# Centre products and taps by batch element, and blocks placed by ScalarE, in the preparation of a long convolution

## The chip, the cores and the metric

The kernel runs on one core of one Trainium2 chip. The metric is the device time of one execution in microseconds (us), the median of several runs. The engines are TensorE (PE; PEld is its weight load), VectorE (DVE), ScalarE (ACT), GpSimd (POOL) and SyncE (SP, which here only issues transfers). All data are float32.

## What is computed

The reference is a decoder of two layers on two sequences of 1024 tokens with 256 features: a long convolution ("Hyena"), cross attention, a slot mixer, axis attention, cross attention again, and a mixture of experts, each followed by a residual sum and a layer norm. The change lies in the start of the first of them. In the reference's names, for `x` as (batch, feature, time):

```
u = w_in @ x + b_in                      # 256 -> 768 features
up = pad(u, 1 on both sides in time)
u = conv_w[:,0]*up[:-2] + conv_w[:,1]*up[1:-1] + conv_w[:,2]*up[2:] + conv_b
v, g0, g1 = u[0:256], u[256:512], u[512:768]      # then two gated long convolutions
```

The long filters come from a small network with a sine, times an exponential decay, plus a bias.

## The kernel before

`build` calls one function per stage; `hyena_prepare` is the first and `hyena_convolve` the second. In each, every engine has its own list of instructions, in the order written, and waits by hand on semaphores.

`hyena_prepare` makes the filters and the 768 features. The features are split into C = 6 chunks of 128 (one per partition). For each chunk c:

- TensorE's `project(c)` (L550) multiplies the weights with the transposed input, in four groups g of 512 tokens: groups 0 and 1 are batch element 0, groups 2 and 3 batch element 1. Each goes to one of PSUM banks 0 to 3.
- ScalarE's `bias(c)` (L604) adds `b_in` and writes a group into `padded`, a buffer for two chunks. Then one instruction over both batch elements, 2048 elements a partition (L638), makes `taps`: the centre product of the three, with `conv_b`. It is also a buffer for two chunks.
- VectorE's `tap(c)` (L653) adds the left and the right product to `taps`, in two instructions of 2048 elements (L658), of which the second waits for the first.
- TensorE's `turn(c)` (L562) transposes `taps` in sixteen 128x128 blocks, four to each of PSUM banks 4 to 7 (index j; j = 0, 1 are batch element 0, j = 2, 3 batch element 1).
- The banks are placed in `V` with one copy each: j = 0, 1 by VectorE (L662, L666), j = 2, 3 by ScalarE (L613, L617). TensorE must wait for the placement of chunk c - 1 before it writes a bank anew.

TensorE's order is `project(c + 1)`, then `turn(c)`. VectorE's is `tap(c + 1)`, then `place(c)`, then a part of the preparation of the convolution: after c = 0 `start_evens`, `mix_evens` and `even_sums` (L424 to L450, L437), after c = 1 and c = 3 a `split` (L459 to L479), after c = 2 another `even_sums`. ScalarE's is `bias(c)`, the centre product, for c = 1 `scale_evens` (L403) and for c = 2 `scale_odds` (L416), then `place(c - 1)`. ScalarE's `scale_evens` first waits for all eight blocks of the filter, to which GpSimd adds a bias by one instruction of 512 elements each (L546). `start_evens` on VectorE waits for `scale_evens`.

In `hyena_convolve` TensorE's first work is `forward` (L757 to L760): complex products, of which each adds one to `spectra`. ScalarE copies the results (L805), and the first instruction of VectorE, an `even_sums` (L437), waits for `spectra` at 2.

Of the kernel before, what the change touches and what calls it, by code (L numbers as in the profile page):

```python
# [22 lines left out]
ALU = mybir.AluOpType  # L23
ACT = mybir.ActivationFunctionType
AX = mybir.AxisListType

B, L, D = 2, 1024, 256
# [4 lines left out]
GROUPS = TILES // 4  # L32
# [52 lines left out]
def new_semaphore(nc, m, name):  # L85

    m.semaphores.append(nc.alloc_semaphore(name))
    return m.semaphores[-1]
# [141 lines left out]
def col(m, name, j=0, rows=P):  # L230
    at = COLS[name][0] + j
    return m.cols[0:rows, at:at + 1]
# [253 lines left out]
def hyena_prepare(nc, d, m):  # L486
# [5 lines left out]
    C = 3 * D // P  # L492
# [6 lines left out]
    with ExitStack() as scope:  # L499
        sem = lambda n: new_semaphore(nc, m, f"pj_{n}")  # L500
        sb = lambda n, shape: scope.enter_context(nc.sbuf_tensor(f"pj_{n}", shape, F32))
        W, padded, taps = sb("w", [P, KD, 3 * D]), sb("padded", [P, 2, B, L + 2]), sb("taps", [P, 2, B, L])
# [5 lines left out]
        loaded, xt_loaded, pads, eps_set = sem("loaded"), [sem(f"xt{g}") for g in range(GROUPS)], sem("pads"), sem("eps")  # L508
        product, biased, centre, tapped, turned = (sem(n) for n in (
            "product", "biased", "centre", "tapped", "turned"))  # L510
        placed = [sem(f"placed{b}") for b in range(B)]
        placing = lambda c, j: (m.V[:, c // 2, 4 * (j % 2):4 * (j % 2) + 4, (j // 2) * D + (c % 2) * P:(j // 2) * D + (c % 2 + 1) * P],
                                m.PS[:, 4 + j, :].rearrange("p (a c) -> p a c", a=4))
        first_loaded = sem("first_loaded")
# [4 lines left out]
        with nc.Block(no_gpsimd_drain=True) as block:  # L519
# [28 lines left out]
            @block.tensor  # L548
            def _(t):
                def project(c):  # L550
                    for g in range(GROUPS):
                        n = GROUPS * c + g
                        if c == 0:
                            t.wait_ge(xt_loaded[g], 16)
                        if n >= 4:
                            t.wait_ge(biased, n - 3)
                        for k in range(KD):
                            ins = t.matmul(m.PS[:, n % 4, :], W[:, k, c * P:(c + 1) * P],  # L558
                                           m.XT[:, k, g * BANK:(g + 1) * BANK], start=k == 0, stop=k == KD - 1)
                        ins.then_inc(product, 1)  # L560

                def turn(c):  # L562
                    t.wait_ge(tapped, 2 * c + 2)
                    for j in range(4):
                        n = 4 * c + j
                        if n >= 4:
                            t.wait_ge(placed[j // 2], 2 * c - 1 + j % 2)
                        else:
                            t.wait_ge(filtered, 5 + j)
                        for i in range(4):  # L570
                            at = (4 * (j % 2) + i) * P
                            ins = t.transpose(m.PS[:, 4 + j, i * P:(i + 1) * P],
                                              taps[:, c % 2, j // 2, at:at + P], m.ident[:, :])
                        ins.then_inc(turned, 1)

                t.wait_ge(mlp_loaded, 48)
                for g in range(2):
                    t.matmul(m.PS[0:64, 4 + g, :], w1[:, :], pe[:, g * BANK:(g + 1) * BANK],
                             start=True, stop=True).then_inc(hidden, 1)
                t.wait_ge(first_loaded, 16)  # L580
                project(0)
                t.wait_ge(loaded, 32)
                t.wait_ge(sined, 1)
                t.wait_ge(one, 1)
                t.wait_ge(out_loaded, 48)
                for a in range(BLOCKS):
                    if a >= 4:
                        t.wait_ge(filtered, a - 3)
                    t.matmul(m.PS[:, 4 + a % 4, :], sine[:, a * P:(a + 1) * P], w2[:, :],
                             start=True, stop=True).then_inc(drawn, 1)  # L590
                for c in range(C):
                    if c + 1 < C:
                        project(c + 1)
                    turn(c)

            @block.scalar
            def _(a):
                def decays(first):
                    for i in range(first, first + 4):
                        if i >= 4:  # L600
                            a.wait_ge(filtered, i - 3)
                        a.activation(decay[:, i % 4, :], rate[:, :], ACT.Exp, scale=negt[:, i:i + 1]).then_inc(decayed, 1)

                def bias(c):  # L604
                    for g in range(GROUPS):
                        a.wait_ge(product, GROUPS * c + g + 1)
                        if c >= 2 and g == 0:
                            a.wait_ge(tapped, 2 * c - 2)
                        at = 1 + BANK * (g % 2)
                        a.activation(padded[:, c % 2, g // 2, at:at + BANK], m.PS[:, (GROUPS * c + g) % 4, :],  # L610
                                     ACT.Identity, bias=col(m, "b_in", c)).then_inc(biased, 1)

                def place(c):  # L613
                    for j in (2, 3):
                        a.wait_ge(turned, 4 * c + j + 1)
                        dst, src = placing(c, j)
                        a.activation(dst, src, ACT.Identity).then_inc(placed[1], 1)  # L617

                a.dma_start(pe[:, :], d["peT"]).then_inc(mlp_loaded, 16)
                a.dma_start(w1[:, :], d["hy_w1T"]).then_inc(mlp_loaded, 16)  # L620
                a.dma_start(m.cols[:, :], d["cols"]).then_inc(mlp_loaded, 16)
                a.dma_start(rate[:, :], rows_of(d["hy_decay"])).then_inc(rate_loaded, 16)
                a.dma_start(negt[:, :], d["negt"]).then_inc(rate_loaded, 16)
                a.wait_ge(rate_loaded, 32)
                a.activation(rate[:, :], rate[:, :], ACT.Exp).then_inc(rated, 1)
                a.wait_ge(rated, 1)
                decays(0)
                a.wait_ge(reduced, 1)
                a.activation(sine[0:64, :], arg[:, :], ACT.Sin).then_inc(sined, 1)
                a.wait_ge(loaded, 32)  # L630
                for c in range(C):
                    bias(c)
                    if c == 0:
                        decays(4)
                    a.wait_ge(biased, GROUPS * c + GROUPS)
                    if c >= 2:
                        a.wait_ge(turned, 4 * (c - 1))
                    a.activation(taps[:, c % 2, :, :], padded[:, c % 2, :, 1:L + 1], ACT.Identity,  # L638
                                 bias=col(m, "conv_b", c), scale=col(m, "conv_w", 3 * c + 1)).then_inc(centre, 1)
                    if c == 1:  # L640
                        a.wait_ge(cv.h_ready, BLOCKS)
                        scale_evens(a, m, cv, 0)
                    if c == 2:
                        scale_odds(a, m, cv, 0)
                    if c >= 1:
                        place(c - 1)
                place(C - 1)

            @block.vector
            def _(v):  # L650
                dve = Steps(v, step)

                def tap(c):  # L653
                    v.wait_ge(centre, c + 1)
                    for n, j in enumerate((0, 2)):
                        if n:
                            v.wait_ge(tapped, 2 * c + 1)
                        v.scalar_tensor_tensor(taps[:, c % 2, :, :], padded[:, c % 2, :, j:j + L],  # L658
                                               col(m, "conv_w", 3 * c + j), taps[:, c % 2, :, :],
                                               ALU.mult, ALU.add).then_inc(tapped, 1)  # L660

                def place(c):  # L662
                    for j in (0, 1):
                        v.wait_ge(turned, 4 * c + j + 1)
                        dst, src = placing(c, j)
                        v.tensor_copy(dst, src).then_inc(placed[0], 1)  # L666

                v.memset(sine[64:65, :], 1.0).then_inc(one, 1)
                v.wait_ge(hidden, 2)
# [17 lines left out]
                for c in range(C):  # L687
                    if c + 1 < C:
                        tap(c + 1)
                    place(c)  # L690

                    if c == 0:
                        start_evens(v, m, cv, 0)
                        mix_evens(v, m, cv, 0)
                        even_sums(v, m, cv, 0)
                    if c == 1:
                        split(v, m, cv, 0)
                    if c == 2:
                        even_sums(v, m, cv, 1)
                    if c == 3:  # L700
                        split(v, m, cv, 1)

# [1873 lines left out]
```

## Time and profile before

| | us |
|---|---|
| median of three runs | 920.36 |
| the three runs | 919.7, 920.36, 926.63 |
| the profiled execution | 920.65 |
| its span in the profile | 918.9 |

Over the span TensorE is busy 82%, VectorE 68%, ScalarE 41% and GpSimd 33%. The stage that is changed takes the first 87 us of the span; the shares of the whole say little about it. The rows further down come from the same execution. "Idle" in brackets is the time in which the engine did nothing just before the instruction, and what ended it. Instructions on one engine overlap by some hundredths of a microsecond, so the cost of one in a queue is read from the start of one to the start of the next.

### The profile page before, as it was taken

How to read it: one execution, taken by the hardware profiler on the slowest of the kernel's cores; microseconds unless marked ns; L12 is line 12 of the kernel's file. 1: busy time of each engine (PE TensorE's matmuls, PEld its weight loads, DVE VectorE, ACT ScalarE, POOL GpSimd, SP SyncE). 2: the span in 40 equal slices, each digit the busy share in tenths (PEclk: the TensorE clock that was granted, in tenths of full speed). 3: DMA queues.
4: the chain of work that ended last, by engine and by line, in shares of the span. 5: the costliest groups of instructions: out<-in, count | busy, mean ns of one | idle time of the engine just before them, and what ended most of it. 6: DMA issues, size and time to landing. Idle time of an engine off the chain costs nothing. (4 is left out here: it accounts for less than half of the span.)

```text
span 918.9 us, 12045 instructions
## 1 busy us (share of the span) xinstructions
PE 752.6 (82%) x3180; PEld 512.1 (56%) x3180; DVE 628.9 (68%) x1514; ACT 375.7 (41%) x867; POOL 305.1 (33%) x279
## 2 busy tenths in 40 slices
PE   6976969816992886786599687898999999999993
PEld 2543424302430674553355466655888888888882
DVE  4896599998989658583769858664653335655556
ACT  4764320201020345622401253412566666666665
POOL 0500012200320400030015710067777747255554
PEclk9997989966997799897999899899999999999997
DMA  8000000000020115100099709423788768788876
GB/s 301 1 1 17 1 0 1 0 0 0 0 92 0 35 32 168 52 1 0 1 321 409 293 7 385 202 82 118 242 256 266 237 181 265 217 223 251 239 234 201
DMA packets 79002, 122.50 MB, mean 133 GB/s; under 512 B 13112, under 2 KB 63352, under 8 KB 77658
## 3 DMA queue, kind: packets, MB, share of 16 engines
q1 hardware_dynamic: 46450, 75.40, 24.6%
q0 software_dynamic: 9216, 25.18, 8.8%
q10 hardware_dynamic: 23272, 21.15, 6.7%
q8 instruction: 30, 0.49, 0.2%
q14 instruction: 34, 0.28, 0.1%
HBM read 64.81 MB, written 56.89 MB: 132 GB/s over the span
## 5 line engine op out<-in xcount | busy, mean ns | idle before, releaser
L2108 PE MATMUL PS<-EW,ex_xgT 128*128 x632 | 164.1, 382 | 0.7 <-ACT ex_xgT L2179 0.7
L2396 DVE TENSOR_TENSOR IV<-IV,PS 128x128 f32<-128x128 f32 x158 | 45.5, 288 | 119.9 <-ACT IV L2185 118.0
L1955 POOL DMA_INDIRECT sorted<-X,ex_row x96 | 97.9, 1020 | 76.3 <-DVE ex_row L2273 47.3
L2108 PEld LDWEIGHTS PS<-EW,ex_xgT 128*128 128x128 f32 x632 | 108.7, 192 | 9.3 <-issue 0.9
L2121 PE MATMUL PS<-EW,IV 128*128 x316 | 94.1, 380 | 0.3 <-DVE IV L2402 0.3
L2179 ACT ACTIVATE ex_xgT<-PS 128x256 f32<-128x256 f32 x158 | 60.7, 384 | 74.6 <-ACT zeros L2191 70.6
L1963 POOL DMA_INDIRECT IV<-sorted,ex_row x64 | 61.8, 966 | 51.4 <-DMA sorted<-zeros 34.9
L2191 ACT ACTIVATE zeros<-PS 128x256 f32<-128x256 f32 x158 | 60.7, 384 | 25.3 <-PE PS L2121 24.5
L2121 PEld LDWEIGHTS PS<-EW,IV 128*128 128x128 f32 x316 | 59.8, 190 | 9.0 <-issue 0.8
L2093 PE MATMUL PS<-ident,ex_xg 128*128 128x128 f32 x316 | 60.6, 274 | 4.0 <-DMA ex_xg<-sorted 3.9
L437 POOL TENSOR_TENSOR X<-cv_sums 128x1024 f32<-128x1024 f32 x4 | 9.4, 2357 | 163.5 <-PE PS L760 148.7
L2093 PEld LDWEIGHTS PS<-ident,ex_xg 128*128 128x128 f32 x316 | 44.6, 142 | 20.4 <-issue 4.5
L2402 DVE COPY IV<-PS 128x128 f32<-128x128 f32 x158 | 45.3, 286 | 10.8 <-PE PS L2115 10.0
L812 ACT ACTIVATE cv_z<-PS 128x512 f32<-128x512 f32 x16 | 8.7, 594 | 91.5 <-PE PS L760 82.9
L2185 ACT ACTIVATE IV<-PS 128x128 f32<-128x128 f32 x158 | 43.8, 278 | 5.0 <-PE PS L2108 5.0
L249 PE MATMUL PS<-FW,ident 128*128 128x512 f32 x12 | 11.1, 1081 | 41.3 <-DVE cv_sums L450 24.4
L558 PE MATMUL PS<-XT,pj_w 128*128 128x512 f32 x96 | 44.9, 623 | 0.0
L331 PE MATMUL PS<-ident,X 128*128 128x128 f32 x152 | 23.1, 282 | 26.2 <-DVE X L309 14.1
L2115 PE MATMUL PS<-ident,IV 128*128 128x128 f32 x158 | 43.1, 273 | 0.0
L285 DVE TENSOR_TENSOR X<-PS,X 128x512 f32<-128x512 f32 x40 | 27.2, 680 | 22.7 <-PE PS L988 9.5
L1963 POOL DMA_INDIRECT FW<-sorted,ex_row x32 | 30.9, 966 | 27.0 <-DMA sorted<-zeros 18.4
L331 PEld LDWEIGHTS PS<-ident,X 128*128 128x128 f32 x152 | 17.0, 144 | 34.5 <-DVE X L309 33.8
(419 smaller groups left out, 1629.7 us busy)
## 6 DMA issues: line engine op xcount, KB each, us to landing
ex_xg<-sorted SPq DMA_DIRECT2D x158, 128.0 KB, 3.6
sorted<-zeros ACTq DMA_DIRECT2D x158, 128.0 KB
sorted<-zeros SPq DMA_DIRECT2D x1, 12800.0 KB, 54.5
EW<-in_experts SPq DMA_DIRECT2D x8, 1536.0 KB, 22.0
sorted<-zeros SPq DMA_DIRECT2D x1, 8192.0 KB, 26.8
XT<-in_xT SPq DMA_DIRECT2D x4, 512.0 KB, 8.5
X<-in_x SPq DMA_DIRECT2D x4, 512.0 KB, 6.1
FW<-in_forward SPq DMA_DIRECT2D x1, 1536.0 KB, 12.6
```

The lines of the kernel that those rows point to most:

```text
L558: ins = t.matmul(m.PS[:, n % 4, :], W[:, k, c * P:(c + 1) * P], m.XT[:, k, g * BANK:(g + 1) * BANK], start=k == 0, stop=k == KD - 1)
L1955: pool.indirect_dma_start(m.sorted[b][:, :], bass.IndirectOffsetOnAxis(ap=row[:, i, k:k + 1], axis=0), m.X[:, i, :], None).then_inc(spread ...
L1963: pool.indirect_dma_start(yg(n), None, m.sorted[b][:, :], bass.IndirectOffsetOnAxis(ap=row[:, i, k:k + 1], axis=0)).then_inc(fetched[n % G ...
L2093: ins = t.transpose(m.PS[:, XB + j % 2, k * P:(k + 1) * P], XG[:, j % RING, k * P:(k + 1) * P], m.ident[:, :])
L2108: ins = t.matmul(m.PS[:, GB + j % 2, 0:D], XGT[:, j % 2, k, :], weights_of(j, k * D), start=k == 0, stop=k == KD - 1)
L2115: t.transpose(m.PS[:, TB + j % 2, 0:P], HG[:, j % 2, :], m.ident[:, :]).then_inc(h_turned, 1)
L2121: t.matmul(m.PS[:, DB + j % 2, 0:D], HGT[:, j % 2, :], weights_of(j, 2 * D), start=True, stop=True).then_inc(downed, 1)
L2179: a.activation(XGT[:, j % 2, :, :], m.PS[:, j % 2, 0:KD * P].rearrange("p (k t) -> p k t", k=KD), ACT.Copy).then_inc(x_ready, 1)
L2185: a.activation(SG[:, j % 2, :], m.PS[:, 2 + j % 2, 0:P], ACT.Silu).then_inc(silued, 1)
L2191: a.activation(Y[:, j % STORES, :], m.PS[:, 6 + j % 2, 0:D], ACT.Copy).then_inc(y_ready, 1)
L2396: v.tensor_tensor(HG[:, j % 2, :], SG[:, j % 2, :], m.PS[:, 2 + j % 2, P:2 * P], ALU.mult).then_inc(h_ready, 1)
L2402: v.tensor_copy(HGT[:, j % 2, :], m.PS[:, 4 + j % 2, 0:P]).then_inc(hT_ready, 1)
```

## The change

The centre product and the two taps of a chunk are each split into one instruction for each batch element (1024 elements). On ScalarE the order within a chunk becomes: bias of groups 0 and 1, centre product of batch element 0, bias of groups 2 and 3, centre product of batch element 1 (for chunk 0 both biases come first, then the last four decays, then the two centre products). VectorE takes the taps of batch element 0 as soon as its centre product is there. TensorE waits for the taps of batch element 0 before j = 0 and for those of batch element 1 before j = 2. ScalarE places all four banks of chunks 0 to 4. For the last chunk ScalarE places j = 2, 3, and VectorE j = 0, 1, after all its other work of the stage. The waits that protect the double buffers are given by batch element too.

```diff
-                    t.wait_ge(tapped, 2 * c + 2)
                     for j in range(4):
                         n = 4 * c + j
+                        if j % 2 == 0:
+                            t.wait_ge(tapped, 4 * c + j + 2)
                         if n >= 4:
-                            t.wait_ge(placed[j // 2], 2 * c - 1 + j % 2)
+                            t.wait_ge(placed, n - 3)
...
-                def bias(c):
-                    for g in range(GROUPS):
+                def bias(c, b):
+                    if c >= 2:
+                        a.wait_ge(tapped, 4 * (c - 2) + 2 * b + 2)
+                    for g in (2 * b, 2 * b + 1):
                         a.wait_ge(product, GROUPS * c + g + 1)
-                        if c >= 2 and g == 0:
-                            a.wait_ge(tapped, 2 * c - 2)
...
+                def centre_tap(c, b):
+                    a.wait_ge(biased, GROUPS * c + 2 * b + 2)
+                    if c >= 2:
+                        a.wait_ge(turned, 4 * (c - 2) + 2 * b + 2)
+                    a.activation(taps[:, c % 2, b, :], padded[:, c % 2, b, 1:L + 1], ACT.Identity,
+                                 bias=col(m, "conv_b", c), scale=col(m, "conv_w", 3 * c + 1)).then_inc(centre, 1)
...
                 def place(c):
-                    for j in (2, 3):
+                    for j in range(4) if c < C - 1 else (2, 3):
...
                 for c in range(C):
-                    bias(c)
                     if c == 0:
+                        bias(0, 0)
+                        bias(0, 1)
                         decays(4)
-                    a.wait_ge(biased, GROUPS * c + GROUPS)
-                    if c >= 2:
-                        a.wait_ge(turned, 4 * (c - 1))
-                    a.activation(taps[:, c % 2, :, :], padded[:, c % 2, :, 1:L + 1], ACT.Identity,
-                                 bias=col(m, "conv_b", c), scale=col(m, "conv_w", 3 * c + 1)).then_inc(centre, 1)
+                        centre_tap(0, 0)
+                        centre_tap(0, 1)
+                    else:
+                        for b in range(B):
+                            bias(c, b)
+                            centre_tap(c, b)
...
                 def tap(c):
-                    v.wait_ge(centre, c + 1)
-                    for n, j in enumerate((0, 2)):
-                        if n:
-                            v.wait_ge(tapped, 2 * c + 1)
-                        v.scalar_tensor_tensor(taps[:, c % 2, :, :], padded[:, c % 2, :, j:j + L],
-                                               col(m, "conv_w", 3 * c + j), taps[:, c % 2, :, :],
-                                               ALU.mult, ALU.add).then_inc(tapped, 1)
-
-                def place(c):
+                    for b in range(B):
+                        v.wait_ge(centre, 2 * c + b + 1)
+                        for n, j in enumerate((0, 2)):
+                            if n:
+                                v.wait_ge(tapped, 4 * c + 2 * b + 1)
+                            v.scalar_tensor_tensor(taps[:, c % 2, b, :], padded[:, c % 2, b, j:j + L],
+                                                   col(m, "conv_w", 3 * c + j), taps[:, c % 2, b, :],
+                                                   ALU.mult, ALU.add).then_inc(tapped, 1)
+
+                def place_last():
                     for j in (0, 1):
-                        v.wait_ge(turned, 4 * c + j + 1)
-                        dst, src = placing(c, j)
-                        v.tensor_copy(dst, src).then_inc(placed[0], 1)
+                        v.wait_ge(turned, 4 * (C - 1) + j + 1)
+                        dst, src = placing(C - 1, j)
+                        v.tensor_copy(dst, src).then_inc(closed, 1)
...
                 for c in range(C):
                     if c + 1 < C:
                         tap(c + 1)
-                    place(c)
...
+                place_last()
```

## Rows read from the trace of the kernel before

**Rows 1.** The waits from 28 to 87 us: total us, times, longest.

```profile
PEld PS L572 <- DVE pj_taps L658: 13.9, 4, 6.8
PE PS L572 <- DVE V L666: 11.6, 3, 6.6
```

**Rows 2.** The timeline of VectorE (start us, length us, instruction, [idle before]).

```profile
13.57 3.72 DVE L677 SCALAR_TENSOR_TENSOR pj_arg<-pj_sine,pj_arg 64x1024 f32<-64x1024 f32 x3
...
30.58 3.24 DVE L658 SCALAR_TENSOR_TENSOR pj_taps<-pj_padded,cols,pj_taps 128x2048 f32<-128x2048 f32 x1
37.08 4.74 DVE L658 SCALAR_TENSOR_TENSOR pj_taps<-pj_padded,cols,pj_taps 128x2048 f32<-128x2048 f32 x2 [3.26 <-ACT pj_taps L638]
41.73 1.28 DVE L666 COPY V<-PS 128x512 f32<-128x512 f32 x2
42.93 1.28 DVE L424 TENSOR_TENSOR cv_sums<-X,cv_sums 128x512 f32<-128x512 f32 x2
...
47.80 4.73 DVE L658 SCALAR_TENSOR_TENSOR pj_taps<-pj_padded,cols,pj_taps 128x2048 f32<-128x2048 f32 x2
...
59.90 4.73 DVE L658 SCALAR_TENSOR_TENSOR pj_taps<-pj_padded,cols,pj_taps 128x2048 f32<-128x2048 f32 x2
...
66.88 4.73 DVE L658 SCALAR_TENSOR_TENSOR pj_taps<-pj_padded,cols,pj_taps 128x2048 f32<-128x2048 f32 x2
...
77.17 4.74 DVE L658 SCALAR_TENSOR_TENSOR pj_taps<-pj_padded,cols,pj_taps 128x2048 f32<-128x2048 f32 x2 [0.65 <-ACT pj_taps L638]
```

**Rows 3.** The timeline of GpSimd: the bias additions to the filter, in short stretches.

```profile
22.19 1.27 POOL L546 TENSOR_TENSOR X<-X,pj_shift 128x512 f32<-128x512 f32 x1 [21.15 <-DVE X L683]
...
28.36 6.60 POOL L546 TENSOR_TENSOR X<-X,pj_shift 128x512 f32<-128x512 f32 x2
31.63 4.57 POOL L546 TENSOR_TENSOR X<-X,pj_shift 128x512 f32<-128x512 f32 x2
```

**Rows 4.** The timeline of TensorE: two projections and the last transposes.

```profile
35.77 7.03 PE L558 MATMUL PS<-XT,pj_w 128*128 128x512 f32 x16
...
44.44 7.03 PE L558 MATMUL PS<-XT,pj_w 128*128 128x512 f32 x16
...
82.65 3.65 PE L572 MATMUL PS<-ident,pj_taps 128*128 128x128 f32 x16 [6.62 <-DVE V L666]
```

**Rows 5.** The timeline of ScalarE: centre product, placements, a bias, the last placement.

```profile
34.95 2.10 ACT L638 ACTIVATE pj_taps<-pj_padded,cols 128x2048 f32<-128x2048 f32 x1
...
38.51 1.06 ACT L617 ACTIVATE V<-PS 128x512 f32<-128x512 f32 x2
...
42.84 0.69 ACT L610 ACTIVATE pj_padded<-PS,cols 128x512 f32<-128x512 f32 x1 [1.03 <-PE PS L558]
...
86.33 0.60 ACT L617 ACTIVATE V<-PS 128x512 f32<-128x512 f32 x1 [0.26 <-PE PS L572]
```

**Rows 6.** The timeline of the convolution: first products, and a later restart of TensorE.

```profile
87.45 2.04 PE L757 MATMUL PS<-cv_t,FW 128*128 128x512 f32 x2 [1.15 <-PEq L519]
...
92.95 1.08 ACT L805 ACTIVATE cv_hs<-PS 128x512 f32<-128x512 f32 x2 [3.50 <-PE PS L760]
...
96.46 1.22 DVE L437 TENSOR_TENSOR cv_t<-cv_sums 128x1024 f32<-128x1024 f32 x1 [11.14 <-PE PS L760]
...
219.25 2.08 PE L757 MATMUL PS<-X,FW 128*128 128x512 f32 x2 [5.01 <-DVE X L479]
```

**Rows 7.** TensorE by half microseconds: stretch, length, busy (instructions), granted clock, DMA.

```profile
80.50:81.00 0.50, 0.00 (x0) 0.84 0.00 0
91.00:91.50 0.50, 0.50 (x3) 0.92 0.00 0
224.00:224.50 0.50, 0.50 (x2) 0.80 0.00 0
456.00:456.50 0.50, 0.50 (x4) 0.81 0.00 0
```

**Rows 8.** The timeline of TensorE ahead of the fall at 456 us.

```profile
454.66 0.63 PE L331 MATMUL PS<-ident,X 128*128 128x128 f32 x4 [1.74 <-ACT X L315]
```

More of the change, by code:

```diff
@@ L510, in hyena_prepare @@
             "product", "biased", "centre", "tapped", "turned"))
-        placed = [sem(f"placed{b}") for b in range(B)]
+        placed, closed = sem("placed"), sem("closed")
         placing = lambda c, j: (m.V[:, c // 2, 4 * (j % 2):4 * (j % 2) + 4, (j // 2) * D + (c % 2) * P:(j // 2) * D + (c % 2 + 1) * P],
@@ L611, in bias @@
                                      ACT.Identity, bias=col(m, "b_in", c)).then_inc(biased, 1)
+                def centre_tap(c, b):
[4 more added lines that the diff above has]
+                                 bias=col(m, "conv_b", c), scale=col(m, "conv_w", 3 * c + 1)).then_inc(centre, 1)
                 def place(c):
-                    for j in (2, 3):
+                    for j in range(4) if c < C - 1 else (2, 3):
                         a.wait_ge(turned, 4 * c + j + 1)
                         dst, src = placing(c, j)
-                        a.activation(dst, src, ACT.Identity).then_inc(placed[1], 1)
+                        a.activation(dst, src, ACT.Identity).then_inc(placed, 1)
                 a.dma_start(pe[:, :], d["peT"]).then_inc(mlp_loaded, 16)
```

## Prediction

> **What bounds the kernel now.** The page came first, then the stretch that the diff touches: `hyena_prepare`, from 28 to 87 us, and the first products of `hyena_convolve` behind it. There the waits were grouped [rows 1], and the timeline of each engine was read. The chain that ended last is followed back only to much later work, so in this stage the limit has to be found from the waits. TensorE waits for VectorE: 13.9 us for taps and 11.6 us for VectorE's placement [rows 1]. VectorE itself hardly waits: in the order of its work it is idle for 3.26 us ahead of the taps of chunk 1 and for 0.65 us ahead of those of chunk 5, each time for the centre product of ScalarE [rows 2]. So VectorE sets the time from 37 to 82 us. TensorE's own round is shorter: from one projection to the next, projection plus transposes, 44.44 - 35.77 = 8.67 us [rows 4]. VectorE's rounds, from taps to taps, are 10.72, 12.10, 6.98 and 10.29 us (differences of the starts in rows 2). At the end, transposes of chunk 5 start only at 82.65, as VectorE's queue holds the placement of chunk 4 behind the taps that end at 81.91 [rows 2, 4].
>
> **What is taken from VectorE.** Two placements a chunk leave it for chunks 0 to 4. One pair costs 42.93 - 41.73 = 1.20 us in the queue [rows 2]. Four pairs stand ahead of the taps of chunk 5: 4.80 us. The fifth pair stands between these taps and the last transposes and is counted below. The last chunk's own pair stays, beside ScalarE's.
>
> **What the split of the taps adds.** Twelve instructions of 2048 elements become 24 of 1024. A pair of 2048 takes 41.73 - 37.08 = 4.65 us until the next instruction starts; the second waits for the first [rows 2]. For 1024 elements the nearest row is three dependent ones in 3.72 us, 1.24 each [rows 2] (on 64 partitions, the free size is the same). I take 1.25 for a dependent step and 1.14 for one that follows without a wait, half of the 2.26 that the second one of 2048 takes (4.65 less 2.39). So a chunk is 2 x (1.25 + 1.14) = 4.78 us: +0.13. The lower bound is nothing added, the upper 4 x 1.25 = 5.0, +0.35 a chunk, 1.8 us over five. I take +0.13, since the rows lie within a few hundredths of it: 4 x 0.13 = 0.52 ahead of chunk 5 and 0.12 in it.
>
> **What the split of the centre gives.** The centre of batch 0 no longer waits for the last two groups of the projection. Of the first wait of 3.26 us one would expect most to go. But the additions of GpSimd (L546) come into it. One alone takes 1.27 us (22.19), yet the two from 31.63 take 4.57, so the first of them 3.3 [rows 3]. It ran while the second tap (30.58, 3.24 us, against 2.37 for one of the pair at 37.08) ran, and the tap was longer too [rows 2, 3]. They take turns: the addition that began at 28.36 was over at about 31.65, the tap ended at 33.82, the next addition 1.14 later. So work with data costs 2.14 us per 2048 tap and 1.14 per addition, one after another. Before, one tap pair met one and a half additions and two more ran in VectorE's idle time for nothing. In the new kernel there are four short taps of 1.07, and as there is no idle time behind them, three whole additions fall between: 28.40 + 4 x 1.07 + 3 x 1.14 = 36.1, and the taps of chunk 1 start at 36.05 instead of 37.08. The saving is 1.03 us, not 3.26. The Trainium skill, in "SBUF — State Buffer", "SBUF: two separate sides", calls the shared ports of VectorE and GpSimd an exclusive lock held for a whole instruction; by that rule, the trace agrees, and the gain here is 1.03 us, where by free sharing it would be about 3. The wait ahead of chunk 5 (0.65 us) goes entirely: its first centre is ready at about 68.7 and the second at 72.1 (below), and VectorE wants them at 71.2 and 73.6.
>
> **VectorE's new times.** Taps of chunk 1: 36.05. Chunk 2: 47.80 - 1.03 - 1.20 + 0.13 = 45.70. Chunk 3: 59.90 - 2.10 - 1.07 = 56.73. Chunk 4: 66.88 - 4.24 = 62.64. Chunk 5: 77.17 - 4.24 - 1.07 - 0.65 = 71.2. They end 4.86 us later, at 76.05.
>
> **Is anything else late then?** TensorE: its first transposes have their second half at 36.1 (the last tap of chunk 0), so projection 2 starts at 37.05 instead of 35.77; with rounds of 8.67 the projections 3, 4 and 5 start at 45.7, 54.4 and 63.1, and chunk 4's transposes at 69.9. The product of the last group reaches ScalarE 42.84 - 35.77 = 7.07 us after a start [rows 4, 5]. Chunk 5: 70.1. ScalarE: bias 0.69, a centre of 1024 between 0.69 and 2.10, by a straight line 1.16, place 0.53, half of a queued pair's 1.06 [rows 5]. The second centre of chunk 5 is ready at 70.1 + 0.7 + 1.2 = 72.0; this hides under the first half of the taps. Chunk 2's is ready at 37.05 + 7.07 + 1.9 = 46.0, wanted at 48.1; here the cover is 2 us, and uncovered it would cost what exceeds them. The ten added placements (5.3 us) and ten added centre starts lie in ScalarE's waits for products: a round needs 4 x 0.69 + 2 x 1.2 + 4 x 0.53 = 7.3 us of 8.67. Behind the placement waits the next chunk's bias, and TensorE for the banks; they have a round of slack, except that bank 4 of chunk 5 comes free at 72.6, ahead of its taps at 73.6. POOL and SP issue nothing else; no DMA is moved.
>
> **The end.** The first half of chunk 5's transposes runs after 73.6, in the shadow of the second half of the taps. The other half starts at 76.05 instead of 82.65: 6.6 us (5.86 of VectorE's queue and 0.74 for the pair of chunk 4's placements that no longer stands in it). Half of the transposes is gone from the tail. All took 86.33 - 82.65 = 3.68 us to ScalarE's last placement, at half clock; the two blocks gone are 1.7 us of them [rows 4, 5]. Sum 6.6 + 1.7 = 8.3 us at unchanged clock; the stage ends at 78.6 instead of 86.93. It is carried on whole: the next thing on VectorE waits for the second product of the convolution (96.46 [rows 6]), and its weights have landed long before.
>
> **The clock.** It fell from 2.4 to 1.2 GHz near 80.6 and rose near 91.0 [rows 7]. The first product needed 92.95 - 87.45 = 5.50 us, the second 96.46 - 92.95 = 3.51: the fall costs 2.0 us there [rows 6]. In the new kernel TensorE is idle for 1.9 us (71.7, where chunk 4's transposes end, to 73.6), then about 1.4 and 1.3, in place of one gap of 6.62 [rows 4]. Does it hold? At 456 us it fell right after a stretch of short transposes, one batch of them (0.63 us) behind a gap of 1.74 us [rows 7, 8], which is much like the stretch here. I think a fall the likelier; then nothing is won in the product. How long it lasts: 3.55 us from the first matmul at 87.45, but nearly 5.0 from that at 219.25 [rows 6, 7], so a restart that falls badly costs (5.0 - 3.55)/2 = 0.7 more. If the last transposes still run at full clock, 0.9 us is won. The two about cancel. The Trainium skill ("TensorE: Matmul & The Clock Gate", "Part 4: PE-mode transpose") says that transposes do not count as activity; by it the clock falls here surely. The row at 456 speaks for it, while no row here proves it.
>
> **Forecast.** The profiled run took 920.65 us, 0.3 above the median of 920.36. 920.65 - 8.3 = 912.35; I say 912.3. Its own range is 910.5 (last transposes fast, upper luck with restarts) to 915 (bad restarts at two or three places further on, and the taps at their upper bound).
>
> **Rivals.**
> - The clock holds through the seam. For: no gap longer than 2 us is left. Against: the row at 456. Another 0.9 for the transposes and 2.0 for the product: 909.4. Chance 0.20.
> - GpSimd gets no turn while the taps run. Then the taps of two chunks end at 37.9, and three additions (3.8 us) follow, to 41.7. ScalarE's scaling waits for them, VectorE's `start_evens` for it (0.5), at 42.3 instead of 40.8, and ScalarE's queue behind it makes the next centre late by 0.4 more: 1.9 us, 914.2. Against: the additions do get turns now. Chance 0.07.
> - ScalarE becomes the bound: if nothing overlaps, and with the odd scaling of 2.2 us, a round is 4 x 0.69 + 2 x 1.16 + 4 x 0.59 + 2.2 = 9.6, against 8.67. Over four rounds 3.7 us: 916.0. It decides once a placement takes over 0.9 us; they take 0.59. Chance 0.10.
> - Slower than before: everything shifts by 8.3 us, and each restart further on can be a long one, 0.7 us each. Twelve of them on the path, all on the bad side, would cost 8.4 us: 920.8. It starts to decide at twelve. The rows show both lengths in this kernel, so luck should fall both ways. Chance 0.03.
>
> **How the numbers follow.** The forecast holds 0.60. The range for eight in ten runs from 908.8 (the clock holds) to 916.0 (ScalarE binds). About 1%, 9.2 us, is what a measurement of this kernel can tell from no change; 8.3 us lies just within. Faster by more: the clock that holds (0.20) and the lucky end of the forecast (0.10), 0.30. Slower by more than 1%: 0.01. Within: 0.69.
>
> **What would show it.** Taps of chunk 1 should start near 36.0 and additions of 3 us lie beside the first four; taps of chunk 5 near 71.2, with no wait for a centre; TensorE's wait on VectorE's placement gone; the last ScalarE placement ending at 77.6 to 78.6; the convolution's first product taking 5.5 (clock fell) or 3.5 us. The forecast is wrong if a 1024 tap costs over 1.3 us, if a wait for ScalarE turns up in the middle chunks, or if the shift at 97 us isn't the shift at the end.

## Result, and the profile after

The changed kernel takes 910.42 us (median of four runs, 909.26 to 911.67), the kernel before 920.15 in the same comparison: ratio 0.988, 95% interval 0.985 to 0.992. The forecast was 912.3, with a range of 908.8 to 916.0. The measured gain of 9.7 us is more than the 8.3 forecast, but it is not the change's own size: further comparisons below put the same kernel at 0.989 and 0.993, and up to the last placement of the stage it gains 7.0 us in each of three profiles of it.

To compare profiles, times in the stage are counted from the start of VectorE's last filter product (L683 before, L694 after). It starts at 27.36 us before and at 26.74 after; over all profiles it varies from 25.6 to 27.9, with the first loads, and also between profiles of one kernel (26.2 to 27.8 for the new one), so it isn't counted.

VectorE's timeline after the change (start us, length us, instruction); these rows answer to [rows 2]:

```profile
26.74 0.69 DVE L694 TENSOR_TENSOR X<-PS,cv_t 128x512 f32<-128x512 f32 x1 [0.17 <-PE PS L590]
27.35 13.20 DVE L669 SCALAR_TENSOR_TENSOR pj_taps<-pj_padded,cols,pj_taps 128x1024 f32<-128x1024 f32 x8
40.47 1.29 DVE L424 TENSOR_TENSOR cv_sums<-X,cv_sums 128x512 f32<-128x512 f32 x2
...
45.34 5.12 DVE L669 SCALAR_TENSOR_TENSOR pj_taps<-pj_padded,cols,pj_taps 128x1024 f32<-128x1024 f32 x4
50.37 2.49 DVE L459 SCALAR_TENSOR_TENSOR cv_sums<-X,cv_sums 128x512 f32<-128x512 f32 x4
...
71.56 5.11 DVE L669 SCALAR_TENSOR_TENSOR pj_taps<-pj_padded,cols,pj_taps 128x1024 f32<-128x1024 f32 x4
76.59 1.28 DVE L677 COPY V<-PS 128x512 f32<-128x512 f32 x2
```

No row of the taps has an idle time: both waits for a centre product are gone. A chunk's four taps take 50.37 - 45.34 = 5.03 us in the queue. GpSimd's last three additions, which answer to [rows 3], each last 2.3 us instead of 1.27:

```profile
27.72 2.27 POOL L546 TENSOR_TENSOR X<-X,pj_shift 128x512 f32<-128x512 f32 x1
...
29.95 2.26 POOL L546 TENSOR_TENSOR X<-X,pj_shift 128x512 f32<-128x512 f32 x1
...
32.17 2.26 POOL L546 TENSOR_TENSOR X<-X,pj_shift 128x512 f32<-128x512 f32 x1
```

The taps beside them (the first three rows) last 2.2 to 2.3 us instead of 1.28 (the fourth row, a tap without an addition beside it):

```profile
28.90 2.18 DVE L669 SCALAR_TENSOR_TENSOR pj_taps<-pj_padded,cols,pj_taps 128x1024 f32<-128x1024 f32 x1
...
31.00 2.29 DVE L669 SCALAR_TENSOR_TENSOR pj_taps<-pj_padded,cols,pj_taps 128x1024 f32<-128x1024 f32 x1
...
33.33 2.19 DVE L669 SCALAR_TENSOR_TENSOR pj_taps<-pj_padded,cols,pj_taps 128x1024 f32<-128x1024 f32 x1
...
49.17 1.28 DVE L669 SCALAR_TENSOR_TENSOR pj_taps<-pj_padded,cols,pj_taps 128x1024 f32<-128x1024 f32 x1
```

The waits from 28 to 80 us, against [rows 1]: TensorE waits for taps only, and no longer for VectorE's placements.

```profile
PEld PS L573 <- DVE pj_taps L669: 6.4, 4, 2.9
PE PS L573 <- DVE pj_taps L669: 5.4, 4, 2.7
```

The end of the stage and the start of the convolution, all engines taken from their timelines, against [rows 4, 5, 6]:

```profile
69.60 1.91 PE L573 MATMUL PS<-ident,pj_taps 128*128 128x128 f32 x16
74.21 1.09 PE L573 MATMUL PS<-ident,pj_taps 128*128 128x128 f32 x8 [2.70 <-DVE pj_taps L669]
76.72 1.97 PE L573 MATMUL PS<-ident,pj_taps 128*128 128x128 f32 x8 [1.42 <-DVE pj_taps L669]
79.84 2.04 PE L767 MATMUL PS<-cv_t,FW 128*128 128x512 f32 x2 [1.15 <-PEq L519]
...
78.73 0.60 ACT L625 ACTIVATE V<-PS 128x512 f32<-128x512 f32 x1 [0.26 <-PE PS L573]
...
85.27 1.08 ACT L815 ACTIVATE cv_hs<-PS 128x512 f32<-128x512 f32 x2 [3.42 <-PE PS L770]
...
88.78 1.23 DVE L437 TENSOR_TENSOR cv_t<-cv_sums 128x1024 f32<-128x1024 f32 x1 [10.91 <-PE PS L770]
```

Half of chunk 5's transposes now runs at 74.21, the other half at 76.72, at half clock (1.97 us against 1.09). From the last filter product, the last placement ends 52.6 us on instead of 59.6, and VectorE's first sum comes at 62.04 instead of 69.10: 7.06 us. Granted clock by half microseconds, against [rows 7]: it fell near 76.5 and rose near 83.3.

```profile
76.00:76.50 0.50, 0.00 (x0) 0.99 0.00 0
83.00:83.50 0.50, 0.50 (x2) 0.69 0.00 0
```

### The profile page after: what moved, and what is told of

Same layout as the page of the kernel before. It is cut to its first block and busy times, and to the rows that moved or that the text cites. A ratio compares the mean times of both kernels' runs of the same rounds, so it can differ in the third digit from the quotient of the medians.

```text
span 907.5 us, 12077 instructions
## 1 busy us (share of the span) xinstructions
PE 750.6 (83%) x3180; PEld 509.5 (56%) x3180; DVE 628.6 (69%) x1516; ACT 381.6 (42%) x883; POOL 304.2 (34%) x279
## 5 line engine op out<-in xcount | busy, mean ns | idle before, releaser
L437 POOL TENSOR_TENSOR X<-cv_sums 128x1024 f32<-128x1024 f32 x4 | 9.4, 2355 | 157.9 <-PE PS L770 143.1
```

## Experiments

All ratios are to the kernel before in the same comparison. "First sum" is VectorE's L437 of the convolution, counted from the last filter product; before 69.10, after 62.04. It also holds what TensorE's clock does to the first products. The end of the last placement, counted in the same way (before 59.57, after 52.59), lies ahead of those products, and the last transposes run at the low clock in both kernels and in the two with one part of the change alone.

**The placements alone.** The kernel before with this:

```diff
-                    for j in (2, 3):
+                    for j in range(4) if c < C - 1 else (2, 3):
...
                     if c + 1 < C:
                         tap(c + 1)
-                    place(c)
...
+                place_last()
```

> The kernel before with the placements alone moved to ScalarE; centre products and taps stay whole. Theory (VectorE's queue sets the stage): four placement pairs (4.8 us) and the 0.65 us idle leave the queue ahead of the taps of chunk 5, which start at about 71.7; the last transposes start near 76.4 and all four banks follow, so the stage ends near 80.7 instead of 86.9, and the time is about 914.4. Rival (ScalarE becomes the bound, or the placements were hidden anyway): VectorE gets new idle time for centre products and the stage ends at 84 or later, time 918 or more.

Measured 915.75 us, ratio 0.993 (0.990 to 0.996). First sum 63.73. VectorE's timeline (first two rows), TensorE's and ScalarE's (last two rows):

```profile
64.00 4.74 DVE L658 SCALAR_TENSOR_TENSOR pj_taps<-pj_padded,cols,pj_taps 128x2048 f32<-128x2048 f32 x2 [0.46 <-ACT pj_taps L638]
...
74.18 4.74 DVE L658 SCALAR_TENSOR_TENSOR pj_taps<-pj_padded,cols,pj_taps 128x2048 f32<-128x2048 f32 x2 [1.73 <-ACT pj_taps L638]
...
62.46 1.97 PE L572 MATMUL PS<-ident,pj_taps 128*128 128x128 f32 x16 [1.36 <-DVE pj_taps L658]
...
78.98 3.67 PE L572 MATMUL PS<-ident,pj_taps 128*128 128x128 f32 x16 [5.93 <-DVE pj_taps L658]
...
83.80 1.10 PE L755 MATMUL PS<-cv_t,FW 128*128 128x512 f32 x2 [1.15 <-PEq L519]
...
71.34 0.69 ACT L610 ACTIVATE pj_padded<-PS,cols 128x512 f32<-128x512 f32 x1 [1.03 <-PE PS L558]
...
82.69 0.60 ACT L617 ACTIVATE V<-PS 128x512 f32<-128x512 f32 x1 [0.26 <-PE PS L572]
```

The stage ends at 83.3, between the two expectations. The placements left the queue as said, but a part came back as waits for the whole centre product, 1.73 us ahead of chunk 5: chunk 3's transposes waited 1.36 us for whole taps, so projection 5 was late, its centre, and VectorE. I had worked with TensorE's round of 8.67 us and not followed this loop. It is not ScalarE's load that does it: ScalarE itself waits 1.03 us for the projection ahead of the last bias of chunk 5 (71.34). The last placement ends 56.0 us after the last filter product, 3.6 us earlier than before. The other 1.8 us of the 5.4 in the first sum come from the clock: it was up again before the first product (the last section has the rows), and from the first product's start to the first sum it took 91.02 - 83.80 = 7.22 us instead of 96.46 - 87.45 = 9.01.

**The split alone.** The new kernel with VectorE's `place` put back:

```diff
-                    for j in range(4) if c < C - 1 else (2, 3):
+                    for j in (2, 3):
...
                         tap(c + 1)
+                    place(c)
...
-                place_last()
```

> The new kernel with the placements as they were (VectorE j = 0, 1 of every chunk); only centre products and taps are by batch element. Theory: the taps of chunk 1 start 1.0 us earlier, the idle 0.65 us goes, five chunks cost 0.38 us more each, and the tail has half the transposes (1.7 us less): the stage ends near 85.4, time about 919. Rival (the split is what pays, because it lets TensorE and VectorE overlap): the stage ends near 82, time about 915.

Measured 919.19 us, ratio 0.996 (0.993 to 0.999). First sum 69.05, which is the kernel before (69.10). The last placement ends at 59.75, against 59.57. So a ratio can lie 0.4% below 1 where the stage gives nothing. TensorE's timeline shows its waits on the placements still there:

```profile
66.00 2.53 PE L573 MATMUL PS<-ident,pj_taps 128*128 128x128 f32 x16 [3.58 <-DVE V L677]
...
83.31 3.65 PE L573 MATMUL PS<-ident,pj_taps 128*128 128x128 f32 x16 [4.97 <-DVE V L677]
```

Its last transposes do not even profit from the halves, since all sixteen wait for VectorE's placement behind the last taps. That is a cost I had counted as a gain of 1.7 us for the split by itself; it needs the placements moved. In the first sum the parts give 5.4 and 0.05 us alone, 7.06 together. Up to the last placement, without the clock's share, they give 3.6 and -0.2 us alone and 7.0 together: half of the gain is there only when both are done.

**Three additions less on GpSimd.** Of the filter's bias, blocks 5 to 7 get only one column of 512:

```diff
-                    pool.tensor_tensor(H[:, i, :], H[:, i, :], shift[:, :], ALU.add).then_inc(cv.h_ready, 1)
+                    w = 2 * D if i < 5 else 1
+                    pool.tensor_tensor(H[:, i, 0:w], H[:, i, 0:w], shift[:, 0:w], ALU.add).then_inc(cv.h_ready, 1)
```

> The new kernel, with GpSimd's last three filter-bias additions (blocks 5, 6, 7) done on 1 of 512 columns only, so the filter's bias is missing in the others. Theory (VectorE and GpSimd take turns, one whole instruction each): the first four taps take 5.0 us instead of 8.1, then the taps of chunk 1 wait about 1 us for their second centre product, and the stage ends 2.4 us earlier than with all additions, near 76.9; time about 908.0. Rival (the additions do not hold the taps, or the later stage absorbs it): the time stays at 910.4.

VectorE's timeline:

```profile
27.32 7.88 DVE L670 SCALAR_TENSOR_TENSOR pj_taps<-pj_padded,cols,pj_taps 128x1024 f32<-128x1024 f32 x6
35.59 2.60 DVE L670 SCALAR_TENSOR_TENSOR pj_taps<-pj_padded,cols,pj_taps 128x1024 f32<-128x1024 f32 x2 [0.38 <-ACT pj_taps L619]
38.11 1.28 DVE L424 TENSOR_TENSOR cv_sums<-X,cv_sums 128x512 f32<-128x512 f32 x2
```

Six taps take 7.88 us, 1.3 each. The eight are done 11.39 us after the last filter product instead of 13.73: 2.34 us, close to the 2.4 expected for the stage; the wait among them is 0.38 us, not 1. The last placement ends 2.35 us earlier too (50.2 against 52.6). The first sum gained only 1.25 (60.79), because the clock stayed low for longer (first product 6.5 us). The time, 913.73 (ratio 0.990, 0.987 to 0.993) and not 908.0, doesn't show the gain; the stage does.

**Extra matmuls to hold the clock.** Three matmuls of 512 columns, read by nobody, around the first half of the last transposes; then the same with a fourth behind the last one.

```diff
                     for j in range(4):
                         n = 4 * c + j
+                        if c == C - 1 and j % 2 == 0:
+                            if j == 0:
+                                t.wait_ge(biased, GROUPS * C)
+                            for _ in range(FILL[j]):       # FILL = {0: 2, 2: 1}
+                                t.matmul(m.PS[:, 0, :], W[:, 0, 0:P], m.XT[:, 0, 0:BANK], start=True, stop=True)
```

> The new kernel with three extra matmuls of 512 columns (0.86 us each) in the idle stretches of TensorE around the first half of the last transposes; their result is read by nobody. Theory (the clock falls because TensorE is idle or does short transposes only): it now holds to the convolution, the last eight transposes take 1.1 instead of 2.0 us and the first product 3.5 instead of 5.4 us, together 2.8 us: time about 907.6. Rival (the clock falls anyway, or the product is not on the path): 910.4, or up to 911 if the extra matmuls are in the way.

> The new kernel with the three extra matmuls of the earlier filler kernel and a fourth behind the last transposes, while ScalarE places the last bank. Theory (in the earlier kernel the clock still fell at 77.8, since TensorE was idle for 1.2 us of the seam after a stretch with two more gaps): it now holds, the first product takes 3.5 us, and VectorE's first sum comes 59.1 us after its last filter product instead of 62.0; time about 907.5. Rival (a seam of half a microsecond and short transposes suffice for a fall): product 5.4 us and the sum at 61 us; time about 909.5.

With three, the last eight transposes ran at full clock (1.09 us), yet the first product still took 5.4 us: 910.83 us, ratio 0.987 (0.981 to 0.992), first sum 61.18. With four, TensorE's and VectorE's timelines show the clock held:

```profile
77.14 1.02 PE L603 MATMUL PS<-XT,pj_w 128*128 128x512 f32 x2
78.73 1.10 PE L775 MATMUL PS<-cv_t,FW 128*128 128x512 f32 x2 [0.57 <-PEq L520]
...
85.95 1.23 DVE L437 TENSOR_TENSOR cv_t<-cv_sums 128x1024 f32<-128x1024 f32 x1 [8.60 <-PE PS L778]
```

First sum 59.72, so 2.3 us won. But the time is 913.09, ratio 0.992 (0.988 to 0.995): nothing is left of it at the end; the new kernel itself has 911.06 in the same comparison. From the first sum to the end this profile takes 829.3 us, where those of the new kernel take 818.7 to 826.2, and TensorE is busy for 684.9 us there with the same instructions that take it 675.2 to 682.3 in those. This profile is of the slowest of the seven runs (916.99). The 2.3 us are real at 86 us and don't arrive. Whether holding the clock there makes later falls worse or this was chance isn't settled.

**The new kernel again.**

> The new kernel itself once more, beside the others on one chip. All theories: VectorE's first sum of the convolution 62.0 us after the start of its last filter product, as in the first profile. If the later part of the program is where the surplus over the stage's own gain came from, the distance from that sum to the end may differ from the first profile's by 1 to 3 us; if the surplus belongs to the change, it is the same within 0.5 us.

> The new kernel again, in five rounds, to place its gain over the kernel before more closely. The stage gives 7.1 us up to VectorE's first sum of the convolution. Theory A (what came on top is a matter of how the later restarts of the clock fall in single executions): the ratio moves towards 913.2 / 920.5, that is 0.992. Theory B (a steady surplus): it stays at 0.988 to 0.989.

Measured 911.06 us, ratio 0.989 (0.984 to 0.994), and 914.02 us, ratio 0.993 (0.990 to 0.996). Taps and placements stand within 0.02 us of the first profile in both. The first sum is at 62.03 in the one and at 63.16 in the other, where the clock stayed low for longer: the first product took 6.5 us (79.30 to 85.84) instead of 5.4. From the first sum to the end, the same instructions took 818.7, 822.3 and 826.2 us in the three profiles; the kernel before took 822.4 in its one. So single executions of one kernel differ by 7 us behind the stage, and the steady part of the gain is the stage's. The clock is part of that difference: TensorE is busy for 675.2, 676.0 and 682.3 us there. It doesn't explain the 3.6 us between the first two. The second, larger comparison gives 0.9926, which is what 7.1 us make (0.9923).

**The convolution held back.** Seven instructions on VectorE at the stage's end:

```diff
                 place_last()
+                v.wait_ge(sined, 1)
+                for _ in range(7):
+                    dve.chain(v.scalar_tensor_tensor(arg[:, :], arg[:, :], 0.5, arg[:, :], ALU.mult, ALU.add))
```

> The new kernel with seven idle-making instructions of 1.25 us on VectorE at the very end of the stage (on a buffer that nobody reads), so that the convolution starts about as late as in the kernel before. Theory A (only the stage's end matters): the time of the kernel before, ratio 0.998 to 1.002. Theory B (the change also helps later, apart from when the convolution starts): 2 to 3 us below the kernel before, ratio 0.997 or less.

Measured 919.31 us, ratio 0.998 (0.996 to 1.000), with the first sum at 70.30. The convolution's first product starts 86.38 - 25.88 = 60.50 us after the last filter product, 0.4 us later than before (60.09) and 7.4 later than in the new kernel (53.10). In the same comparison the time is 5.3 us above the new kernel's and 1.1 below that of the kernel before. This fits theory A: most of the gain comes through when the convolution starts. That 1 or 2 us come in another way is not excluded, as the first sum is 1.2 us later than before and the time still no longer.

**Improvements.** First, chunks 0 and 3 whole again; then the last three additions on VectorE; then both.

```diff
+                v.wait_ge(out_loaded, 48)
+                for i in range(ON_POOL, BLOCKS):      # ON_POOL = 5; GpSimd adds to blocks 0 to 4
+                    v.wait_ge(filtered, i + 1)
+                    v.tensor_tensor(H[:, i, :], H[:, i, :], shift[:, :], ALU.add).then_inc(cv.h_ready, 1)
                 v.wait_ge(pads, 2)
```

```diff
+                    if c not in SPLIT:          # SPLIT = (1, 2, 4, 5)
+                        v.wait_ge(centre, 2 * c + 2)
+                        for n, j in enumerate((0, 2)):
+                            if n:
+                                v.wait_ge(tapped, 4 * c + 2)
+                            v.scalar_tensor_tensor(taps[:, c % 2, :, :], padded[:, c % 2, :, j:j + L],
+                                                   col(m, "conv_w", 3 * c + j), taps[:, c % 2, :, :],
+                                                   ALU.mult, ALU.add).then_inc(tapped, 2)
```

> The new kernel with chunks 0 and 3 whole again (one centre product, two taps of 2048), the others by batch element. Theory (a split costs 0.38 us of VectorE's queue for each chunk, and chunks 0 and 3 gain nothing from it): the stage is 0.4 to 0.8 us shorter; time 0.5 to 1 us below the new kernel's. Rival (a whole centre product is late wherever it is used, as in the kernel with the placements alone): a wait of 1 us or more for ScalarE turns up ahead of the taps of chunk 3, and the time is up to 1 us above the new kernel's.

> The new kernel with the last three filter-bias additions on VectorE, ahead of its taps, instead of GpSimd. Theory (turns of whole instructions): three additions cost VectorE 1.8 us and about 0.4 for the last GpSimd addition still running, instead of 3.1 us of waiting, so the taps of chunk 1 start 8.1 - 5.0 - 2.2 = 0.9 us earlier against the last filter product and the stage ends 0.9 us earlier; time about 909.5. Rival (the extra work of VectorE weighs as much as the waits): no difference.

> The new kernel with chunks 0 and 3 whole and the last three filter-bias additions on VectorE. Theory (both savings are in VectorE's queue and add up, 0.55 and 1.0 us in the single profiles): the first sum comes 60.5 us after the last filter product instead of 62.0, the time is 1.5 us below the new kernel's. Rival (with fewer waits at the start, a whole centre or ScalarE is late later): 61 us or more, and no difference in time.

Chunks 0 and 3 whole: the last placement 0.74 us earlier, 913.43 us, ratio 0.990 (0.986 to 0.995); no wait for a centre product turns up. Additions on VectorE: 0.97 us earlier, 911.22 us, ratio 0.990 (0.988 to 0.993). The new kernel has 911.06 in the same comparison, so neither gain shows in the time, and the two times expected are not met. The rows of the additions and the taps behind them:

```profile
27.02 2.17 DVE L699 TENSOR_TENSOR X<-X,pj_shift 128x512 f32<-128x512 f32 x3
29.12 10.14 DVE L670 SCALAR_TENSOR_TENSOR pj_taps<-pj_padded,cols,pj_taps 128x1024 f32<-128x1024 f32 x8
```

Three additions in 2.1 us, and then eight taps without a collision. Both together: 909.98 us beside 914.02 for the new kernel in the same comparison, ratio to before 0.988 (0.985 to 0.991). The taps of chunk 5 start at 43.25 against 44.82, 1.57 us earlier, nearly the sum of the parts (0.71 and 0.97). In its profile the first sum came at 57.94, since there the clock held through the seam by itself:

```profile
72.71 1.09 PE L576 MATMUL PS<-ident,pj_taps 128*128 128x128 f32 x8 [1.82 <-DVE pj_taps L694]
75.22 1.09 PE L576 MATMUL PS<-ident,pj_taps 128*128 128x128 f32 x8 [1.43 <-DVE pj_taps L694]
77.52 1.10 PE L796 MATMUL PS<-cv_t,FW 128*128 128x512 f32 x2 [1.20 <-PEq L522]
```

The clock's holding can't be put down to these gaps. The kernel with chunks 0 and 3 whole has the same ones within 0.05 us, and there the clock had fallen by the second half of the transposes (1.93 us instead of 1.09):

```profile
73.07 1.10 PE L575 MATMUL PS<-ident,pj_taps 128*128 128x128 f32 x8 [1.82 <-DVE pj_taps L693]
75.59 1.93 PE L575 MATMUL PS<-ident,pj_taps 128*128 128x128 f32 x8 [1.42 <-DVE pj_taps L693]
78.67 2.05 PE L791 MATMUL PS<-cv_t,FW 128*128 128x512 f32 x2 [1.15 <-PEq L521]
```

The median of the kernel with both is 4.0 us below the new kernel's in one comparison, more than the 1.6 of the queue; the two intervals (0.985 to 0.991 and 0.990 to 0.996) overlap, so the difference in time isn't certain, and how often the clock holds in it is not known from one profile.

## Why the prediction held, and where it was off

- **Placements taken from VectorE (4.8 us).** Right; TensorE's wait on them is gone, and ScalarE never became the bound. A queued one costs ScalarE 0.5 us.
- **Taps of chunk 1 only 1.03 us earlier, for the additions' turns.** Right in mechanism and nearly in size: 35.44 - 26.74 = 8.70 us after the last filter product, against 37.08 - 27.36 = 9.72. Without three of the additions the eight taps are done 2.3 us earlier.
- **What the split adds.** This is the term that was mis-sized: 4.78 us a chunk foreseen, 5.03 measured. A tap of 1024 lasts 1.28 us, where my nearest row had 1.24, and its distance to the next is 1.31 when it waits and 1.20 when not. The nearest row had 64 partitions and a constant as its factor, the taps have 128 and read theirs from `cols`; which of these makes the difference is not shown. Over chunks 1 to 5 it is 5 x 0.25 = 1.25 us, and 8.3 - 1.25 = 7.05 is what was measured: 6.98 up to the last placement, 7.06 up to the first sum. My upper bound (5.0) was below the truth.
- **The wait ahead of chunk 5.** It went, as said. But it needs the split: with placements moved alone it grew to 1.73 us. The parts are not additive, and costing them one by one against the old order hid that.
- **The tail.** Half of the transposes did leave it, at half clock, as foreseen, and only because the placement moved too.
- **The clock.** It fell, as held likelier (the chance that it holds was 0.20), and the first product took 5.43 us in the first profile. Which way it goes is luck in part: of two kernels with the same gaps at the seam it fell in one and held in the other. "Bad restarts" exist: 6.5 us in the kernel with few additions, and a first sum 1.1 us later in another profile of the new kernel. The rule that transposes are no activity, which I let speak for a fall, does not hold for the transposes here (below).
- **The total.** 912.3 stood on a stage gain of 8.3; the stage gave 7.1, and the first four runs came out 2 to 3 us lower than that. All 14 runs of the new kernel have a median of 912.0. So the number is met partly by two errors that cancel: a tap priced too low, and comparisons of four runs that lay to the good side. That is luck. The chance of 0.30 for more than 1% has to be read in that light: 0.988 in one comparison, 0.993 in a larger one.
- **The rivals.** "The clock holds" happened in one other kernel's profile, not in the first of this one. "GpSimd gets no turn" and "ScalarE binds" are excluded by the rows above. That the rest of the program gives a gain back is real in size for single executions: 7.5 us between profiles of one kernel.

## What to carry to other kernels

Two parts of a change that feed one loop of engines (projection, bias, centre, taps, transposes, placement) should be costed together: up to the last placement, moving work off the bound engine paid 3.6 us alone, splitting paid nothing alone, and both paid 7.0. Splitting an instruction only pays where somebody waits for its first half; elsewhere it costs its overhead, here 0.38 us a chunk. And a gain of some microseconds in a program whose TensorE clock falls 13 to 20 times should be read at a mark just behind the changed stage, since the rest of the program alone varies by more.

## What the runs showed of the hardware

VectorE's taps, with two SBUF inputs, and GpSimd's additions slowed each other as if they took turns: beside each other, a tap of 1.28 us took 2.2 and an addition of 1.27 took 2.26, and a new tap and a new addition began only every 2.2 us. Here the additions were cheaper on the engine that they collide with (2.1 us for three) than the collisions were (four taps in 35.44 - 27.35 = 8.09 us instead of 5.03, so 3.1 us); that moved the taps of chunk 1 forward by 0.97 us.

Transposes can raise TensorE's clock. In the kernel with placements alone, TensorE idled from 73.1 to 79.0, then did only transposes, for 3.6 us at 0.5, and the clock was up at 83.3, before the first ordinary matmul (stretch, length, busy and instructions, granted clock, DMA share, GB/s):

```profile
79.00:82.60 3.60, 3.60 (x16) 0.50 0.00 0
83.00:83.50 0.50, 0.00 (x0) 0.72 0.00 0
83.80:85.00 1.20, 1.20 (x3) 1.00 0.26 31
```

Time alone doesn't do that: in the kernel with the convolution held back, TensorE was idle for eight microseconds at the low clock, and it stayed low. Transposes can also hold it: in the kernel with both improvements TensorE did nothing but 32 transposes in the 8.3 us ahead of the convolution, 3.9 us of work, at full clock throughout. One row of each:

```profile
78.00:86.00 8.00, 0.00 (x0) 0.50 0.00 0
...
69.20:77.50 8.30, 3.87 (x32) 1.00 0.00 0
```

The Trainium skill ("TensorE: Matmul & The Clock Gate", "Part 4: PE-mode transpose") says that full clock doesn't engage for transposes, since they don't count as busy in the same way; the rise with placements alone and these 8.3 us speak against it for the float32 transposes here. They don't always suffice: in the kernel before, the sixteen from 82.65 did not raise the clock before 91.0 [rows 4, 7]. And whether short gaps are survived varies from profile to profile. Gaps of 1.8, 1.4 and 1.2 us with only transposes between were survived in one profile and ended in a fall in another, and with the three extra matmuls the clock fell behind gaps of 0.97, 0.56 and 1.20 us.
